# Two normalisations and a ball projection in one block, and routed sums added by accumulating transfers

**Profiler page.** How to read it: one execution, slowest core, us unless ns; L and a number is a source line. 1 busy time by engine, 2 the same in 40 slices (tenths; PEclk the granted TensorE clock), 3 DMA queues, 4 the chain that set the end, 5 groups by cost and what they waited for, 6 DMA issues and landing times. The chain is left out here.

```text
span 1931.2 us, 35849 instructions
## 1 busy us (share of the span) xinstructions
PE 1785.3 (92%) x11920; PEld 1581.0 (82%) x11920; DVE 1530.3 (79%) x3293; ACT 1313.7 (68%) x2671; POOL 1241.9 (64%) x916
## 2 busy tenths in 40 slices
PE   5999999999999999999999999964899999997884
PEld 4888888988888889898888888854799989986453
DVE  4888889889888898898898988977566667665845
ACT  3778788788888887888888878853455545552122
POOL 3888888888888898888988988841132323210153
PEclk8999999999999999999999999986899999997997
DMA  3778788797787877977978778650111110107165
GB/s 106 138 143 165 139 157 149 150 161 133 149 157 141 161 142 151 163 138 144 166 144 159 142 144 166 130 99 31 50 30 52 38 33 21 23 11 247 30 135 145
DMA packets 625912, 230.80 MB, mean 120 GB/s; under 512 B 577128, under 2 KB 597832, under 8 KB 625736
## 3 DMA queue, kind: packets, MB, share of 16 engines
q1 hardware_dynamic: 622664, 224.41, 58.2%
q0 software_dynamic: 3072, 4.20, 1.3%
HBM read 33.75 MB, written 10.49 MB: 23 GB/s over the span
## 5 line engine op out<-in xcount | busy, mean ns | idle before, releaser
L543 POOL TENSOR_TENSOR l_halves<-l_probs,l_halves 128x1024 f16<-128x1024 f32 (+7 forms) x384 | 601.5, 1581 | 63.9 <-ACT l_halves L719 62.9
L818 DVE TENSOR_REDUCE l_pT_lo<-l_turned 128x1024 fp32r<-128x1024 f16 (+1 forms) x320 | 351.3, 1106 | 45.5 <-DMA l_turned<-l_halves 29.6
L643 PE MATMUL PV<-l_pT_hi,l_v_hi 128*128 128x256 f32 (+1 forms) x1152 | 325.7, 283 | 7.5 <-ACT l_pT_hi L731 4.9
L719 ACT ACTIVATE l_halves<-l_probs 128x1024 f16<-128x1024 f32 (+7 forms) x384 | 307.8, 806 | 31.3 <-DMA l_turned<-l_halves 27.4
L644 PE MATMUL PV<-l_pT_lo,l_v_hi 128*128 128x256 f32 (+1 forms) x1152 | 326.5, 283 | 0.0
L645 PE MATMUL PV<-l_pT_hi,l_v_lo 128*128 128x256 f32 (+1 forms) x1152 | 325.6, 283 | 0.0
L731 ACT ACTIVATE l_pT_hi<-l_turned 128x1024 fp32r<-128x1024 f16 (+1 forms) x320 | 302.6, 966 | 11.6 <-PE PV L645 10.6
L710 ACT ACTIVATE l_probs<-S,l_neg_max 128x1024 f32<-128x1024 f32 (+6 forms) x256 | 229.7, 897 | 31.6 <-DVE l_neg_max L805 26.4
L799 DVE TENSOR_REDUCE l_part_max<-S 128x1 f32<-128x1024 f32 (+6 forms) x256 | 241.3, 948 | 3.5 <-PE S L627 3.1
L1156 POOL TENSOR_TENSOR l_probs<-l_probs,l_row_inv 128x512 f32<-128x512 f32 x64 | 66.6, 1041 | 275.6 <-DVE l_row_inv L1364 275.6
L643 PEld LDWEIGHTS PV<-l_pT_hi,l_v_hi 128*128 128x128 f32 x1152 | 221.5, 192 | 12.7 <-ACT l_pT_hi L731 5.9
(11 more groups left out here) (277 smaller groups left out, 4990.5 us busy)
## 6 DMA issues: line engine op xcount, KB each, us to landing
l_swapped<-l_crossed SPq DMA_DIRECT2D x256, 128.0 KB, 2.6
l_swapped<-in_wqkv SPq DMA_DIRECT2D x16, 384.0 KB, 3.0
l_turned<-l_halves SPq DMA_TRANSPOSE x384, 4.2
moe_wgu<-in_w_gu SPq DMA_DIRECT2D x16, 352.0 KB
routed<-moe_zeros SPq DMA_DIRECT2D x8, 512.0 KB, 7.5
l_late_hi<-l_v_hi SPq DMA_DIRECT2D x28, 128.0 KB, 2.3
l_late_lo<-l_v_lo SPq DMA_DIRECT2D x28, 128.0 KB, 2.4
moe_wdown<-in_w_down SPq DMA_DIRECT2D x16, 176.0 KB
```

Of the source, the lines that this page charges most:

```text
L543: pool.tensor_tensor(halves[:, n % HALVES, 0:m, 1, :], probs[:, n % 3, 0:m * P].rearrange("p (n c) -> p n c", c=P), halves[:, n % HALVES, ...
L643: pe.matmul(PV[:, cols], v_hi[:, k, :], hi, start=(k == 0), stop=False)
L719: act.activation(halves[:, n % HALVES, 0:m, 0, :], probs[:, n % 3, 0:m * P].rearrange("p (n c) -> p n c", c=P), ACT.Copy).then_inc(halved_ ...
L818: dve.tensor_reduce(pT_lo[:, CHUNKS.index((j, g)) % 2, 0:m, :], turned[:, SHARES.index((j, g // 2)) % 3, start:start + m, 1, :, :].rearran ...
```

**Old kernel.**

| what | value |
|---|---|
| median of three runs | 1933.87 us |
| the profiled execution | 1933.23 us |
| its span in the trace | 1931.2 us |
| TensorE busy | 1785.3 us (92%) |
| VectorE busy | 1530.3 us (79%) |
| ScalarE busy | 1313.7 us (68%) |
| GpSimd busy | 1241.9 us (64%) |
| mean granted clock of TensorE | 0.967 |

**Task.**

```python
x = _layernorm(x + attention0(x))

# ball projection
out = jnp.einsum('bln,nk->blk', x, weight) * scale          # [256, 256], [256]
v_norm = jnp.maximum(jnp.linalg.norm(out, axis=-1, keepdims=True), 1e-7)
out = out * (jnp.tanh(v_norm) / (v_norm + 1e-7))
o_norm = jnp.maximum(jnp.linalg.norm(out, axis=-1, keepdims=True), 1e-7)
out = out * jnp.minimum(0.99 / o_norm, 1.0)
x = _layernorm(x + out)

x = _layernorm(x + window_attention(x))

# experts: each token goes to 4 of 16, its rows are summed
y = jnp.zeros((T + 1, h), x.dtype).at[buf.reshape(-1)].add(eout.reshape(-1, h))[:T]
shared = jax.nn.silu(x @ sw_gate) * (x @ sw_up) @ sw_down
x = _layernorm(x + y + shared)
```

**Patch.**

`ball_projection` and the two calls of `norm_stage` around it become one function, `ball_stage`, with one block. The first turned rows are kept as one f32 copy, the weight is multiplied by the scale ahead, and a tile's product is taken in f32 from these two (two products instead of six). All eight pairs of products stay in PSUM, so the copy of them to SBUF goes, and the norms, the factors and the additions are worked out in two halves. ScalarE normalises the tiles, as scale and bias, instead of VectorE. In `expert_mix` only the even array is loaded; the odd one is added to it by GpSimd's accumulating transfers.

```diff
-def ball_projection(nc, core, weight, scale, xT_hi, xT_lo, meanwhile):
+def ball_stage(nc, core, weight, scale, xT_hi, xT_lo, loads, splits):
...
+        def product_of(g):
+
+            return S[:, g, :] if g < 4 else PV[:, :] if g == 4 else TP[:, g - 5, :]
...
+            pool.tensor_tensor(w_scaled[:, :, :], w_raw[:, :, :], scale_all[:, :].unsqueeze(1).to_broadcast([P, KT, D]), ALU.mult).then_inc(w_done, 1)
+            splits(pool)
...
-                    parts = [(x, w, k) for k in range(KT) for x, w in ((xT_hi, w_hi), (xT_hi, w_lo), (xT_lo, w_hi))]
-                    for n, (x, w, k) in enumerate(parts):
-                        last = pe.matmul(TP[:, g % 3, j * D:(j + 1) * D], x[:, k, toks], w[:, k, :],
-                                         start=(n == 0), stop=(n == len(parts) - 1))
+                    for k in range(KT):
+                        last = pe.matmul(product_of(g)[:, j * D:(j + 1) * D], xT[:, k, toks], w_scaled[:, k, :],
+                                         start=(k == 0), stop=(k == KT - 1))
                 last.then_inc(pair_done, 1)
+
+            pe.wait_ge(core.ident_in, 32)
+            turn(0, 0)
+            turn(0, 1)
+            turn(0, 2)
+            turn(0, 3)
+            project(0)
+            project(1)
+            turn(0, 4)
+            turn(0, 5)
+            project(2)
+            turn(0, 6)
+            turn(0, 7)
+            for g in range(3, PAIRS):
+                project(g)
+            for g in range(PAIRS):
+                turn(1, g)
...
         @block.scalar
         def _(act):
...
+            def normalise(nth, c):
+                act.wait_ge(offset_done, at(nth, GROUPS, c + 1))
+                for t in range(PER * c, PER * (c + 1)):
+                    act.activation(Y[:, t, :], Y[:, t, :], ACT.Identity, bias=offset[:, t:t + 1], scale=rstd[:, t:t + 1]).then_inc(tile_ready, 1)
...
+            for c in range(GROUPS):
+                root(0, c)
+                if c >= 1:
+                    normalise(0, c - 1)
+                if c >= 2:
+                    copy(2 * (c - 2))
+            normalise(0, 3)
+            for g in range(4, PAIRS, 2):
+                copy(g)
+            for half in range(2):
+                for t in range(8 * half, 8 * half + 8):
+                    square(t)
+                length(half)
+            for c in range(GROUPS):
+                root(1, c)
+                normalise(1, c)
+                if c >= 1:
+                    high(2 * (c - 1))
+                    high(2 * (c - 1) + 1)
+            high(PAIRS - 2)
+            high(PAIRS - 1)
 
         @block.vector
         def _(dve):
...
+            for c in range(GROUPS):
+                variance(0, c)
+                if c >= 1:
+                    inverse(0, c - 1)
+                if c >= 2:
+                    copy(2 * (c - 2) + 1)
+            inverse(0, 3)
+            for g in range(5, PAIRS, 2):
+                copy(g)
+            into_ball(0)
+            add(range(8))
+            variance(1, 0)
+            variance(1, 1)
+            into_ball(1)
+            add(range(8, 12))
+            inverse(1, 0)
+            add(range(12, 16))
+            inverse(1, 1)
+            variance(1, 2)
+            low(0)
+            low(1)
+            variance(1, 3)
+            inverse(1, 2)
+            low(2)
+            low(3)
+            inverse(1, 3)
+            for g in range(4, PAIRS):
+                low(g)
...
-            for n in range(2):
-                sp.wait_ge(added[n], 16 * E // 2)
+            sp.wait_ge(added[0], 16 * E // 2)
             for c in range(GROUPS):
-                for of, y in zip(routed, (y_even, y_odd)):
-                    sp.dma_start(y[:, PER * c:PER * (c + 1), :], rows(of)[:, PER * c:PER * (c + 1), :]).then_inc(y_in[c], 16)
+                group = slice(PER * c, PER * (c + 1))
+                sp.dma_start(y[:, group, :], rows(routed[0])[:, group, :]).then_inc(y_in[c], 16)
...
+            pool.wait_ge(added[1], 16 * E // 2)
             for c in range(GROUPS):
-                pool.wait_ge(y_in[c], 32)
-                for t in range(PER * c, PER * (c + 1), 2):
-                    pool.tensor_tensor(y_even[:, t:t + 2, :], y_even[:, t:t + 2, :], y_odd[:, t:t + 2, :], ALU.add).then_inc(paired, 1)
+                group = slice(PER * c, PER * (c + 1))
+                pool.wait_ge(y_in[c], 16)
+                pool.dma_start(y[:, group, :], rows(routed[1])[:, group, :], accum_op=ALU.add).then_inc(paired[c], 16)
...
+                dve.wait_ge(paired[c], 16)
                 for t in range(PER * c, PER * (c + 1)):
-                    dve.wait_ge(paired, t // 2 + 1)
                     dve.wait_ge(s_added, t + 1)
-                    dve.tensor_tensor(Y[:, t, :], Y[:, t, :], y_even[:, t, :], ALU.add).then_inc(summed, 1)
+                    dve.scalar_tensor_tensor(out=Y[:, t, :], in0=Y[:, t, :], scalar=1.0, in1=y[:, t, :],
+                                             op0=ALU.mult, op1=ALU.add).then_inc(summed, 1)
```

More of the change, by code:

```diff
@@ L879, in _ @@
                 turn(h, aheads_of(h))
-def ball_projection(nc, core, weight, scale, xT_hi, xT_lo, meanwhile):
-    Y, TP = core.Y, core.TP
+def ball_stage(nc, core, weight, scale, xT_hi, xT_lo, loads, splits):
+    Y, TP, S, PV, ident = core.Y, core.TP, core.S, core.PV, core.ident
+    GROUPS, PER = 4, TILES // 4
+    STEPS = 9
     with ExitStack() as ctx:
@@ L890, in sem, with norm_sem @@
             return core.ctx.enter_context(nc.semaphore("ball_" + n))
-        w_raw, w_hi, w_lo = sb("w_raw", [P, KT, D]), sb("w_hi", [P, KT, D], F32R), sb("w_lo", [P, KT, D], F32R)
-        scale_all = sb("scale_all", [P, D])
-        out, squares = sb("out", [P, TILES, D]), sb("squares", [P, 2, D])
+        def norm_sem(n):
+            if n not in core.norm_sems:
+                core.norm_sems[n] = core.ctx.enter_context(nc.semaphore(f"norm_{n}"))
+            return core.norm_sems[n]
+        w_raw, w_scaled, scale_all = sb("w_raw", [P, KT, D]), sb("w_scaled", [P, KT, D]), sb("scale_all", [P, D])
@@ L895, in ball_projection @@
+        xT = sb("xT", [P, KT, T])
+        squares = sb("squares", [P, 2, D])
+        stats, moments = sb("stats", [P, TILES, 6]), sb("moments", [P, TILES, 2])
+        var_eps, std, rstd, offset = (sb(n, [P, TILES]) for n in ("var_eps", "std", "rstd", "offset"))
         sq_sum, norm, v_norm, tanh, den, inv, factor, o_norm, bound = (sb(n, [P, TILES]) for n in (
             "sq_sum", "norm", "v_norm", "tanh", "den", "inv", "factor", "o_norm", "bound"))
-        w_in, scale_in, w_hi_done, w_split, pair_done, out_done, squared, rooted, tanh_done, step = (sem(n) for n in (
-            "w_in", "scale_in", "w_hi_done", "w_split", "pair_done", "out_done", "squared", "rooted", "tanh_done", "step"))
@@ L899, in ball_projection @@
-        zero = sb("zero", [P, 1])
-        zeroed = sem("zeroed")
-        def loads(sp):
+        w_in, scale_in, w_done, first_turned = (sem(n) for n in ("w_in", "scale_in", "w_done", "first_turned"))
+        copied = [sem("copied_even"), sem("copied_odd")]
+        statistics, variance_done, root_done, inverse_done, tile_ready, turned, hi_done, lo_done = (norm_sem(n) for n in (
+            "statistics", "variance_done", "root_done", "inverse_done", "tile_ready", "turned", "hi_done", "group_free"))
@@ L903, in loads, with turned_of, _ @@
+        pair_done, squared, rooted, tanh_done, step, added, offset_done = (sem(n) for n in (
+            "pair_done", "squared", "rooted", "tanh_done", "step", "added", "offset_done"))
+        block = ctx.enter_context(nc.Block())
+        def product_of(g):
+            return S[:, g, :] if g < 4 else PV[:, :] if g == 4 else TP[:, g - 5, :]
+        def turned_of(nth, g):
+            return TP[:, g % 3, :] if nth == 0 else S[:, g % 4, :]
+        @block.sync
+        def _(sp):
             sp.dma_start(w_raw[:, :, :], weight.rearrange("(k p) n -> p k n", p=P)).then_inc(w_in, 16)
@@ L904, in loads, with _ @@
             sp.dma_start(scale_all[:, :], scale.partition_broadcast(P)).then_inc(scale_in, 16)
-        def splits(pool):
-            pool.memset(zero[:, :], 0.0).then_inc(zeroed, 1)
-            pool.wait_ge(zeroed, 1)
+            loads(sp)
+        @block.gpsimd
+        def _(pool):
             pool.wait_ge(w_in, 16)
-            pool.tensor_tensor(w_hi[:, :, :], w_raw[:, :, :], zero[:, :].unsqueeze(2).to_broadcast([P, KT, D]), ALU.add).then_inc(w_hi_done, 1)
-            pool.wait_ge(w_hi_done, 1)
-            pool.tensor_tensor(w_lo[:, :, :], w_raw[:, :, :], w_hi[:, :, :].bitcast(F32), ALU.subtract).then_inc(w_split, 1)
@@ L914, in ball_projection, with turn @@
-        meanwhile(loads=loads, splits=splits)
-        block = ctx.enter_context(nc.Block())
+            pool.wait_ge(scale_in, 16)
+            pool.tensor_tensor(w_scaled[:, :, :], w_raw[:, :, :], scale_all[:, :].unsqueeze(1).to_broadcast([P, KT, D]), ALU.mult).then_inc(w_done, 1)
+            splits(pool)
```

(127 more changed lines are left out.)

6 lines of the change are left out of this document (4 added, 2 removed).

**Effect.** The edit saved 1.0% of the run time.

The kernel after took 1911.83 us (median of four executions, 1909.67 to 1913.17) against 1933.29 us of the kernel before beside it (1931.68 to 1935.06): a ratio of 0.9898 with a 95% interval of 0.9883 to 0.9914, or 19.7 us less (16.6 to 22.6). The medians differ by 21.5 us. The profiled executions have spans of 1931.2 and 1911.2 us, 20.0 us apart; these 20.0 us are what the rows can account for.

A forecast was written before the change was run, and what follows sets the result against it. The prediction took the ball stage as 65.4 us serial, overlapped by nothing, and VectorE's last additions as slowed beside GpSimd. Its sum was 1933.9 - 9.4 (stage) - 4.3 (last sum) = 1920.2 us, range 1913 to 1927 us.

The forecast's parts named there:

- overlap inside one block: Ball stage between the two attentions: its three serial parts would overlap in one block, 65.4 to 56 us, 9.4 us less.
- The rival, cheaper work: Ball stage: the cheaper arithmetic brings the gain; in the old three blocks, about 56 us; no chance given.
- Start to first product: Ball stage, opening: 10.5 us until TensorE's first product.
- Products with the later turns and the low clock: Ball stage, TensorE: 16.3 us for 32 products, 4 us of later turns between them, 1.5 us of low clock.
- From the last product to the last factors: Ball stage: 5 us for last squares, root, two table loads, tanh and the factors of the second half.
- From there to the end: Ball stage, close: 18.7 us in which four groups are added, normalised, turned and split between VectorE and ScalarE.
- The end of the kernel: Last sum of routed outputs: without GpSimd's adds, VectorE's first two groups need about 7.6 us, not 12.94; 5.3 us gained.
- a late transfer: Last sum: 1 us taken off the gain in case an accumulating transfer lands late; the first must be in by 1905.1 us.
- The way to be slower: Last sum: accumulating transfers at scatter pace, 63 us for 2 MB, kernel ends about 1960 us; chance of slower 0.05.
- the step that nothing outside these two places would move: Rest of the kernel: the sum has only the ball stage's 9.4 us and the last sum's 4.3 us, nothing for other code.

**Why the prediction was right in its direction and too small in its size.**

The forecast was 1920 us, 1913 to 1927. The measured median of 1911.83 us is faster, as forecast, and 1.2 us under the range: 13.7 us were forecast, 21.5 us measured between the medians (19.7 us by the ratio). The forecast started from 1933.87 us; the measured ratio takes that to 1914.1 us, just inside the range.

**The main cause, overlap inside one block, was right.** The forecast said that the ball stage's three parts, one after another before, would overlap and shrink from 65.4 to 56 us. The stage measured 54.05 us, 11.3 us less, more than half of the whole gain. With the same new arithmetic put in order inside the one block the stage took 71.3 us (some 3 us of it the low clock at the start of its products in that execution), longer than before the change, and the kernel 1931.9 us: without the overlap the stage gains nothing, neither from the new arithmetic nor from the barriers between the old blocks being gone. With only the products held back behind the last turned tile it took 60.2 us. With only the second overlap undone (all squares, factors and additions ahead of the second statistics) it took 62.3 us. Both overlaps count, each known to some 3 us. The rival, cheaper work, was worth 3.4 us of the stage: with the single f32 copy and two products a tile alone, in the old three blocks, the stage took 61.95 us. The ball stage alone, with the old last sum, made the kernel 13.1 us faster.

**The terms of the stage.** Start to first product: 10.5 us forecast, 9.8 us measured. Products with the later turns and the low clock: 16.3 + 4 + 1.5 = 21.8 us forecast, 18.2 us measured (1306.35 to 1324.54 us). This is the term of the stage that was mis-sized: 1.53 us for three full-precision products was taken as the pace, but it includes the last one's tail; back to back a product costs 0.43 us, so 32 cost 13.8 us, which is 2.5 of the 3.6 us. The Trainium skill (FP8 and Floating Point Precision, section TensorE Precision Notes) has a full f32 product as four passes through the array; 256 columns in four passes at 2.4 GHz are an estimate of 0.43 us, and the trace agrees. From the last product to the last factors: 5 us forecast, 6.2 us measured. From there to the end: 18.7 us forecast, 19.8 us measured. Two small misses the other way, of 1.2 and 1.1 us, left the sum 2 us high.

**The end of the kernel.** The forecast took 5.3 us for VectorE no longer adding beside GpSimd and gave 1 us back for a late transfer. The trace has 4.95 us in all, the wait for a transfer being 0.36 us. The additions of the first two groups gave 4.2 us of it, and two instructions on 128x4 numbers that had also run beside GpSimd's additions (0.71 and 0.73 us, then 0.17 and 0.16 us) another 1.1 us; the accumulating transfers alone in the old kernel made it 5.2 us faster. In the kernel with the ball stage alone, where GpSimd still added, four of VectorE's additions took 3.58 us; without GpSimd's they took 1.43 us in every group, as they did before the change in the two groups behind GpSimd's last addition. By the Trainium skill (GPSIMD Engine Reference, section 1. Specifications) GpSimd shares its SBUF interfaces with VectorE and contends with VectorE instructions that have two SBUF inputs; these additions have two, and the traces agree.

**The way to be slower did not come.** It was that an accumulating transfer moves at the scatter's pace, 3.9 us for 128 KB, and the kernel ends at 1960 us. The four transfers of 512 KB were issued between 1884.09 and 1889.5 us and each group was there when VectorE came to it, save 0.36 us for the first, at 1890.47 us.

**What failed is the step that nothing outside these two places would move.** The sum was 1933.9 - 9.4 - 4.3, with no term for the rest. Of the 6.3 us between the forecast 13.7 us and the 20.0 us between the two traces, the stage gives 1.9 us, the end 0.7 us, and code that was not changed 3.7 us: two stretches of it were 2.8 us shorter each, the first attention 2.5 us longer, all else 0.6 us shorter. One is systematic: VectorE stood for 2.7 us at the jump back of the window attention's loop, waiting for nothing that the profile shows, in the kernel before (and 1.08 us once more shortly after), in the one with the transfers alone (2.62 and 1.08 us) and, without the second wait, in the one with the cheaper work in three blocks (2.64 us); in all five kernels with the one-block stage both waits were gone. In the three traces with the wait, two or three transfers on a queue of the kind "instruction" fall into the 7 to 8 us from the jump on; in the other five, none. So the wait goes with instructions being loaded at the jump. It went away when VectorE's program ahead of the loop changed; that the place of the loop's code in that program decides it is argued only, as no run moved it by itself. The other is the router's 64 products: 12.67 us before and 12.64 us with the transfers alone, 9.82 us after, but 12.74 us in the kernel with the new stage put in order, and 9.9 to 11.0 us in the other four. It follows the granted clock, 0.55 before and in the kernel in order, 0.73 in the kernel after, and not the change: the clock falls from 2.4 to 1.2 GHz while TensorE works on these products of 16 columns, earlier in some traces than in others. The Trainium skill (TensorE: Matmul & The Clock Gate, section Part 1: The HAM clock gate) says that the gate's timing runs free of the kernel's start, so that one kernel has different numbers of products at the low clock from run to run; the traces fit it with 9.8 to 12.7 us for the same 64 products, but no two of them are of one kernel. Against these two the first attention ended 2.5 us later in the traced execution after the change; over all traces the start of the ball stage lay between 1290.0 and 1296.5 us, so a difference of 2.5 us between two single traces says nothing there.

**What to carry to other kernels.**

Where short stages with an engine barrier between them each leave one engine idle, price the merged stage by laying each engine's program out in time, since here the gain was the overlap (14 to 17 us between the same work in order and interleaved) more than the cheaper arithmetic (3 us). Look for VectorE instructions with two inputs in SBUF that run beside GpSimd's: handing GpSimd's additions to accumulating transfers brought four of VectorE's from 3.55 to 1.43 us. And give a forecast of 1% a term for what unchanged code does by itself: here single stretches moved by 3 us with the clock and with one stall at a loop's jump.

**What was not expected of the hardware.**

- One jump back of a loop cost VectorE 2.6 to 2.7 us in the three kernels that kept the three blocks ahead of it (in two of them 1.1 us more shortly after), and nothing in the five with the one block. The profile shows transfers on an instruction queue at the jump in those three alone. What decides whether they are needed stays open.
- A tiny VectorE instruction can take over 2 us beside GpSimd. In the ball stage the offsets of 128x4 numbers took 2.30 us at 1307.63 us, where they take 0.16 us elsewhere; GpSimd was on a subtraction of 128x1024 numbers, from 1307.57 to 1309.91 us, and the offsets were done at 1309.93 us, as if they had waited for its end:

```profile
1307.57 2.34 POOL L1258 TENSOR_TENSOR l_wq_lo<-l_wq_raw,l_wq_hi 128x1024 fp32r<-128x1024 f32 x1
```

ScalarE's third group had to wait for these offsets (2.21 us), so GpSimd's splitting of the next stage's weights lies on the new stage's path at this place. What moving it would bring was not tried.
- The products in order started once at a granted clock of 0.62 and once at 1.00, in two kernels with the same order on TensorE; that alone was 3 us. Why the clock rose earlier in the one stays open.
